# A two-stage kernel: the third block of the experts' up-projections cut in two, left-over products of two tiles side by side, and four weight buffers

## The edit

The rows of the two up weights (w1 and w3 of an expert, 682 together) are laid out as 704 columns instead of 768: the gate's 341 units in three blocks, with the up product's units 320 to 340 (padded to 32 columns) in the free part of the gate's third block, then the up product's first 256 units in two blocks, and its units 256 to 319 as 64 left-over columns. Of two tiles the left-over products go to the lower and the upper half of the output rows of one PSUM bank, one after the other in the program (`left_over`). VectorE's one product per tile becomes three smaller ones (`whole_units`, `left_units`). The scaled weights and the transposed tokens have four buffers instead of two; ScalarE makes them two tiles ahead instead of one, and TensorE's down product and VectorE's scaling of the output come two tiles behind instead of one. The down product's third block contracts 96 rows instead of 128. ScalarE copies 704 columns per tile instead of 768.

```diff
--- before.py
+++ after.py
@@ -23,6 +23,10 @@
 HID = 341
 HID_CHUNKS = -(-HID // 128)
 HID_WIDE = 128 * HID_CHUNKS
+WHOLE_UNITS = 128 * (HID // 128)
+SPLIT_UNIT = WHOLE_UNITS + 64
+UNITS = WHOLE_UNITS + 96
+UP_COLS = 2 * WHOLE_UNITS + 128 + 64
 LN_EPS, RMS_EPS = 1e-5, 1e-6
 MASKED = -1e30
 ALL_TOKENS = BATCHES * TOKENS
@@ -109,7 +113,7 @@
         eps_ident = sb("eps_ident", [128, 128])
         wq_rot = sb("wq_rot", [128, HEADS, HEAD_DIM])
         wk = sb("wk", [128, 2, KV_HEADS, HEAD_DIM])
-        w13e = sb("w13e", [128, EXPERTS, 2 * HID_WIDE])
+        w13e = sb("w13e", [128, EXPERTS, UP_COLS])
         w2e = sb("w2e", [128, EXPERTS, HID_CHUNKS, DIM])
         minus_half = sb("minus_half", [128, PER_GROUP])
         ln_eps = sb("ln_eps", [128, PER_GROUP])
@@ -204,14 +208,16 @@
         tile_in = first_space[:, 0:UNROLL * ROW].rearrange("p (u c) -> p u c", u=UNROLL)
         table_diag = first_space[:, UNROLL * ROW:UNROLL * ROW + 2 * CHOICES * TILES_PER_CHOICE].rearrange(
             "p (t n) -> p t n", t=2)
-        w13 = hid[:].rearrange("p c n -> p (c n)")[:, 0:4 * HID_WIDE].rearrange("p (u n) -> p u n", u=2)
+        w13_more = sb("w13_more", [128, 2, UP_COLS])
+        w13 = [hid[:].rearrange("p c n -> p (c n)")[:, UP_COLS * n:UP_COLS * (n + 1)] for n in range(2)]
+        w13 += [w13_more[:, n, :] for n in range(2)]
         expert_out = rope_q[:].rearrange("p r n -> p (r n)").rearrange("p (u c) -> p u c", u=UNROLL)
         tile_row = sb("tile_row", [1, CHOICES * TILES_PER_CHOICE], I32)
         tile_expert = sb("tile_expert", [1, CHOICES * TILES_PER_CHOICE], I32)
         zero_rows = sb("zero_rows", [128, DIM])
         list_pads = sb("list_pads", [128, LISTS, ROW])
 
-        tokT = sb("tokT", [128, 2, 128])
+        tokT = sb("tokT", [128, 4, 128])
         expert_space = probsT[:].rearrange("p h n -> p (h n)")
         act_g, hhT = (expert_space[:, 2 * n * HID_WIDE:2 * (n + 1) * HID_WIDE].rearrange("p (u n) -> p u n", u=2)
                       for n in range(2))
@@ -684,28 +690,30 @@
             def weights(n, u):
 
                 expert = act.value_load(tile_expert[0:1, bass.ds(n, 1)], min_val=0, max_val=EXPERTS - 1)
-                if since(n, 2):
-                    act.wait_ge(S("u_psum"), n - 1)
-                act.activation(w13[:, u % 2, :], w13e[:, bass.ds(expert, 1), :].rearrange("p e n -> p (e n)"),
+                if since(n, 4):
+                    act.wait_ge(S("left_psum"), n - u % 2 - 2)
+                act.activation(w13[u % 4], w13e[:, bass.ds(expert, 1), :].rearrange("p e n -> p (e n)"),
                                ACT.Copy, scale=norm2[:, 0:1]).then_inc(S("weights_done"), 1)
 
             def columns(n, u):
                 act.wait_ge(S("tokT_psum"), n + 1)
-                if since(n, 2):
-                    act.wait_ge(S("u_psum"), n - 1)
-                act.copy(tokT[:, u % 2, :], pa[u % 2][:, 0:128]).then_inc(S("tokT_done"), 1)
+                if since(n, 4):
+                    act.wait_ge(S("left_psum"), n - u % 2 - 2)
+                act.copy(tokT[:, u % 4, :], pa[u % 2][:, 0:128]).then_inc(S("tokT_done"), 1)
 
             def expert(n, u):
-                if not (isinstance(n, int) and n == TILES - 1):
-                    weights(n + 1, u + 1)
+                more = not (isinstance(n, int) and n >= TILES - 2)
+                if more:
+                    weights(n + 2, u + 2)
                 act.wait_ge(S("g_psum"), n + 1)
                 if since(n, 2):
                     act.wait_ge(S("hh_done"), n - 1)
                 act.activation(act_g[:, u % 2, :], pb[u % 2][:, 0:HID_WIDE], ACT.Silu).then_inc(S("g_done"), 1)
-                if not (isinstance(n, int) and n == TILES - 1):
-                    columns(n + 1, u + 1)
-            weights(0, 0)
-            columns(0, 0)
+                if more:
+                    columns(n + 2, u + 2)
+            for n in range(2):
+                weights(n, n)
+                columns(n, n)
             tiles(act, expert)
 
         @block.vector
@@ -1048,13 +1056,21 @@
                 dve.wait_ge(S("table_psum"), n + 1)
                 dve.tensor_copy(table[:], pb[n][0:1, 0:CHOICES * TILES_PER_CHOICE]).then_inc(S("tables_done"), 1)
 
-            def expert(n, u):
+            def whole_units(n, u):
                 dve.wait_ge(S("g_done"), n + 1)
                 dve.wait_ge(S("u_psum"), n + 1)
                 if since(n, 2):
                     dve.wait_ge(S("e_psum"), n - 1)
-                dve.tensor_tensor(hhT[:, u % 2, :], pb[2 + u % 2][:, 0:HID_WIDE], act_g[:, u % 2, :], ALU.mult
-                                  ).then_inc(S("hh_done"), 1)
+                dve.tensor_tensor(hhT[:, u % 2, 0:WHOLE_UNITS], pb[2 + u % 2][:, 0:WHOLE_UNITS], act_g[:, u % 2, 0:WHOLE_UNITS],
+                                  ALU.mult)
+                dve.tensor_tensor(hhT[64:96, u % 2, WHOLE_UNITS:], pb[u % 2][96:128, WHOLE_UNITS:HID_WIDE],
+                                  act_g[64:96, u % 2, WHOLE_UNITS:], ALU.mult).then_inc(S("whole_done"), 1)
+
+            def left_units(n, u):
+                side = slice(64 * (u % 2), 64 * (u % 2) + 64)
+                dve.wait_ge(S("left_psum"), n - u % 2 + 2)
+                dve.tensor_tensor(hhT[0:64, u % 2, WHOLE_UNITS:], pb[3][side, WHOLE_UNITS:HID_WIDE],
+                                  act_g[0:64, u % 2, WHOLE_UNITS:], ALU.mult).then_inc(S("hh_done"), 1)
 
             def scale_out(n, u, turn, choice):
 
@@ -1068,24 +1084,28 @@
                 dve.tensor_copy(token[:, u:u + 1], tile_in[:, u, ROW_TOKEN:ROW_TOKEN + 1]
                                 ).then_inc(S("token_done"), 1)
 
-            def turn(i, choice, count=UNROLL):
+            def turn(i, count=UNROLL, choice=None):
                 for u in range(count):
                     n = UNROLL * i + u
-                    expert(n, u)
-                    if u >= 1:
-                        scale_out(n - 1, u - 1, i, choice)
-                    elif since(n, 1):
-
-                        scale_out(n - 1, UNROLL - 1, i - 1, choice)
-
-            turn(0, 0)
+                    of = choice if choice is not None else int(n - 2 >= TILES_PER_CHOICE)
+                    whole_units(n, u)
+                    if u % 2:
+                        left_units(n, u)
+                    if since(n, 2):
+                        scale_out(n - 2, (u - 2) % UNROLL, i if u >= 2 else i - 1, of)
+                    if u % 2 == 0:
+                        left_units(n, u)
+
+            turn(0)
             with dve.Fori(1, CHANGE_TURN) as i:
-                turn(i, 0)
-            turn(CHANGE_TURN, 0)
-            with dve.Fori(CHANGE_TURN + 1, WHOLE_TURNS) as i:
-                turn(i, 1)
-            turn(WHOLE_TURNS, 1, LAST_TILES)
-            scale_out(TILES - 1, LAST_TILES - 1, WHOLE_TURNS, 1)
+                turn(i, choice=0)
+            for i in range(CHANGE_TURN, CHANGE_TURN + 2):
+                turn(i)
+            with dve.Fori(CHANGE_TURN + 2, WHOLE_TURNS) as i:
+                turn(i, choice=1)
+            turn(WHOLE_TURNS, LAST_TILES)
+            for n in range(TILES - 2, TILES):
+                scale_out(n, n % UNROLL, WHOLE_TURNS, 1)
 
         @block.tensor
         def _(pe):
@@ -1303,26 +1323,36 @@
                 return pe.value_load(tile_expert[0:1, bass.ds(n, 1)], min_val=0, max_val=EXPERTS - 1)
 
             def up(n, u):
+                weights, tokens = w13[u % 4], tokT[:, u % 4, :]
                 pe.wait_ge(S("weights_done"), n + 1)
                 pe.wait_ge(S("tokT_done"), n + 1)
                 if since(n, 2):
                     pe.wait_ge(S("g_done"), n - 1)
+                    pe.wait_ge(S("whole_done"), n - 1)
                 for c in range(HID_CHUNKS):
-                    last = pe.matmul(pb[u % 2][:, cols(c)], w13[:, u % 2, cols(c)], tokT[:, u % 2, :], start=True, stop=True)
+                    last = pe.matmul(pb[u % 2][:, cols(c)], weights[:, cols(c)], tokens, start=True, stop=True)
                 last.then_inc(S("g_psum"), 1)
-                if since(n, 2):
+                if u % 2 and since(n, 2):
                     pe.wait_ge(S("hh_done"), n - 1)
-                for c in range(HID_CHUNKS):
-                    last = pe.matmul(pb[2 + u % 2][:, cols(c)], w13[:, u % 2, cols(HID_CHUNKS + c)], tokT[:, u % 2, :], start=True, stop=True)
+                for c in range(2):
+                    last = pe.matmul(pb[2 + u % 2][:, cols(c)], weights[:, cols(HID_CHUNKS + c)], tokens, start=True, stop=True)
                 last.then_inc(S("u_psum"), 1)
+
+            def left_over(u):
+                for side in range(2):
+                    of = (u - 1 + side) % 4
+                    last = pe.matmul(pb[3][64 * side:64 * side + 64, WHOLE_UNITS:HID_WIDE], w13[of][:, UP_COLS - 64:],
+                                     tokT[:, of, :], start=True, stop=True)
+                last.then_inc(S("left_psum"), 2)
 
             def down(n, u, e):
```

(27 more changed lines are left out.)

## The computation

```python
HID = int(8 / 3 * C)          # 341, C = 128
...
probs = jax.nn.softmax(flat @ router_w.T, axis=-1)
tp, ti = jax.lax.top_k(probs, TOPK)          # TOPK = 2 of NE = 8
...
for e in range(NE):
    hh = jax.nn.silu(flat @ w1[e].T) * (flat @ w3[e].T)      # 341 inner units
    out = out + weights[:, e:e + 1] * (hh @ w2[e].T)
return x + out.reshape(Bx, Tx, Cx)
```

## The kernel as it stood

| | us |
|---|---|
| median of 3 runs | 1403.28 |
| lowest and highest | 1402.14, 1404.52 |
| the profiled execution | 1403.08 |
| its span | 1401.3 |
| PE busy in the span | 1312.5 (94%) |
| ACT, DVE, POOL busy | 1091.6, 924.8, 1006.3 |
| mean granted clock of TensorE, share of full speed | 0.981 |

### Its profile

How to read it: one execution, slowest core, us unless ns; L and a number is a source line. 1 busy time by engine, 2 the same in 40 slices (tenths; PEclk the granted TensorE clock), 3 DMA queues, 4 the chain that set the end, 5 groups by cost and what they waited for, 6 DMA issues and landing times.

```text
span 1401.3 us, 43820 instructions
## 1 busy us (share of the span) xinstructions
PE 1312.5 (94%) x11300; PEld 1091.6 (78%) x11301; DVE 924.8 (66%) x3178; ACT 1091.6 (78%) x2955; POOL 1006.3 (72%) x1146
## 2 busy tenths in 40 slices
PE   6999999999999999999998299999999999999996
PEld 4676666666666666666675199999999999999996
DVE  4788888888888888888888334444444444444443
ACT  2698989898989898989897277777777777777774
POOL 2368787877777777777876757777777677777776
PEclk9999999999999999999999599999999999999998
DMA  2721111111111111121201244444444544444443
GB/s 103 239 57 65 49 64 49 64 49 64 49 62 51 64 49 64 49 66 48 66 33 38 69 64 63 62 61 64 62 61 64 75 65 61 62 63 61 61 63 38
DMA packets 124177, 89.83 MB, mean 64 GB/s; under 512 B 17264, under 2 KB 111088, under 8 KB 123888
## 3 DMA queue, kind: packets, MB, share of 16 engines
q0 software_dynamic: 47072, 35.03, 18.2%
q1 hardware_dynamic: 76208, 53.23, 13.0%
q10 hardware_dynamic: 864, 1.19, 0.2%
HBM read 41.75 MB, written 47.64 MB: 64 GB/s over the span
## 4 chain that ended last, share of the span: by engine, by line
PE 45%; POOL 30%; issue 14%; DVE 7%; ACT 2%; DVEq 1%; DMA 1%; POOLq 0%; ACTq 0%; SPq 0%
POOL sorted L505 15%; PE pb L1311 13%; PE pb L1316 12%; PE pa L1324 6%; PE pb L1324 6%; POOL rstd L451 2%; PE pa L1333 2%; POOL rstd L421 2%; POOL rrms L428 2%; POOL ln_rstd L460 2%; POOL adj_eps L407 2%; PE pa L1181 2%; DVE stats L769 2%; DVE agg_gram L781 1%; POOL minus_mean L459 1%
## 5 line engine op out<-in xcount | busy, mean ns | idle before, releaser
L530 POOL DMA_INDIRECT out<-rope_q,token x270 | 420.1, 1556 | 167.5 <-issue 126.0
L689 ACT ACTIVATE hid<-w13e,attention_pack 128x768 f32 x270 | 252.5, 935 | 139.3 <-issue 134.4
L1056 DVE TENSOR_TENSOR probsT<-pb,probsT 128x384 f32<-128x384 f32 x270 | 150.6, 558 | 287.3 <-ACT probsT L704 274.0
L505 POOL DMA_INDIRECT sorted<-rows,slot x248 | 241.7, 975 | 84.8 <-issue 82.5
L1311 PE MATMUL pb<-tokT,hid 128*128 128x128 f32 x1620 | 229.7, 278 | 1.1 <-ACT tokT L696 1.0
L1316 PE MATMUL pb<-tokT,hid 128*128 128x128 f32 x1620 | 225.8, 276 | 0.0
L1311 PEld LDWEIGHTS pb<-tokT,hid 128*128 128x128 f32 x1620 | 203.6, 193 | 6.1 <-issue 1.9
L1316 PEld LDWEIGHTS pb<-tokT,hid 128*128 128x128 f32 x1620 | 203.5, 193 | 0.0
L601 ACT ACTIVATE probs<-pb,neg_max 128x128 f32<-128x128 f32 x512 | 182.3, 406 | 0.4
L1181 PE MATMUL pa<-gnn_pack,hid 128*128 128x128 f32 x1024 | 122.8, 278 | 8.3 <-ACT hid L575 8.3
L1181 PEld LDWEIGHTS pa<-gnn_pack,hid 128*128 128x128 f32 x1024 | 116.7, 192 | 17.2 <-ACT hid L575 17.2
(11 more groups left out here) (206 smaller groups left out, 2666.2 us busy)
## 6 DMA issues: line engine op xcount, KB each, us to landing
probs<-sorted SPq DMA_DIRECT2D x270, 66.0 KB, 2.0
xs<-in_x SPq DMA_DIRECT2D x32, 256.0 KB, 2.6
adj_in<-in_adj SPq DMA_DIRECT2D x32, 256.0 KB
out<-xs SPq DMA_DIRECT2D x32, 256.0 KB, 2.2
out<-rope_q,token POOLq DMA_INDIRECT x270, 3.3
sorted<-rows,slot POOLq DMA_INDIRECT x248, 2.3
w13e<-in_w13e SPq DMA_DIRECT2D x1, 3072.0 KB, 14.2
out<-zero_rows SPq DMA_DIRECT2D x1, 2048.0 KB, 23.0
```

Of the source, the lines that this page charges most:

```text
L505: pool.indirect_dma_start(t["sorted"][:], bass.IndirectOffsetOnAxis(ap=slot_of(d)[:, n, k:k + 1], axis=0), rows_of(d)[:, n, :], None).then ...
L530: pool.indirect_dma_start(t["out"][:], bass.IndirectOffsetOnAxis(ap=token[:, u:u + 1], axis=0), expert_out[:, u, :], None, compute_op=ALU. ...
L689: act.activation(w13[:, u % 2, :], w13e[:, bass.ds(expert, 1), :].rearrange("p e n -> p (e n)"), ACT.Copy, scale=norm2[:, 0:1]).then_inc(S ...
L1056: dve.tensor_tensor(hhT[:, u % 2, :], pb[2 + u % 2][:, 0:HID_WIDE], act_g[:, u % 2, :], ALU.mult).then_inc(S("hh_done"), 1)
```

## Forecast, written ahead of the run

The prediction took TensorE to bound the second stage; its terms summed as 1403.3 - 28 (places saved) + 2 (stage edges), about 1377 us, range 1371 to 1392 us.

## On the chip

Change in run time: +0.77%.

| | before | after |
|---|---|---|
| median, us | 1402.76 (4 runs) | 1414.08 (4 runs, 1413.36 to 1414.65) |
| span of the profiled execution, us | 1401.3 | 1412.4 |
| mean granted clock of TensorE | 0.981 | 0.978 |

The kernel became slower: the ratio is 1.0077, with a 95% interval from 1.0064 to 1.0089.

The account below looks back on a forecast made before the run.

Parts of the forecast that it names:

- a gain of 30 us: Second stage, TensorE: 18 record places a tile instead of 19, saving at most 270 x 0.1115 = 30 us.
- TensorE bounds the stage: Second stage: 19 matmul records a tile without gap, 0.1115 us each, 2.12 us a tile, 572 us for 270 tiles.
- Four half-width records take two places: Left-over up products of two tiles: the 64-column halves run at the same time, giving 18 places a tile, 2.01 us.
- The price read from attention: Attention product with 32 columns: 32 records in 1.08 us, 26 ns a record, a quarter of 0.1115.
- If the overlap is only partial: Left-over pair standing alone between full products: it takes three places and the saving is 15 us.
- the strongest way to a slower kernel: Left-over pairs: halves run serially, switching costs one more place per pair, 15 us; 1420 us with edges; slower had chance 0.06.
- The other engines keep up: Second stage, at 2.01 us a tile: ScalarE's copy shrinks about 8%, VectorE gains some 0.4 us, GpSimd stays just under.
- The deeper order costs one or two us: Start and end of the second stage: the deeper order adds one or two us.

## Review

### Why the prediction was wrong

The prediction named 1377 us, 26 us faster. Measured were 1414.08 us, 11 us slower (ratio 1.0077, 1.0064 to 1.0089), outside the stated range of 1371 to 1392 us. A place is here the 0.1115 us that one full-width matmul record holds TensorE.

**The main cause.** The left-over products of two tiles, 64 columns each, were to run side by side in two places, where the same work took four places before. They do run side by side. But a group of half-width products between full-width ones costs 0.30 us once, for going to half width and back: in one pair of tiles of the changed kernel the up product's places end at 1120.39 us, the pair starts 0.09 us later, its two pairs of records start 0.16 us apart instead of 0.11, the transpose starts 0.21 us behind the second of them, and the down product 0.17 us behind the transpose. With two places of work the pair costs 0.52 us; four full-width records cost 0.446. So a gain of 30 us (135 pairs x 0.223) turned into a loss of about 10 us (135 x 0.074). With the same products made at full width, and nothing else touched but where VectorE reads them, the kernel took 1405.3 us instead of 1414.1. The split into work and crossing is shown by two kernels: with the pair made twice in one group, the second pair added 0.22 us, just the two places; with both products in the same half the group grew by 0.21 us, so the overlap was real. Against the full-width kernel, and with each kernel's places of work taken off, the crossing comes to 0.30, 0.29 and 0.28 us in the three kernels with half width. What TensorE does in that time the runs do not separate; in the trace the group's first weight load starts only with its first product, where a full-width record's starts 0.11 us ahead of it. The Trainium skill says in "TensorEngine Tiling (Array Packing)", section "Key Properties", that changing the tiling mode drains TensorE, while tiles of one mode load and multiply in parallel. The runs agree with both halves of it: the way in and back cost 0.30 us, and the two halves' products overlapped.

Step by step:

- *TensorE bounds the stage, at 0.1115 us a record with no gap, 2.12 us a tile.* Right in the main: in the changed kernel the steady chain of waits is TensorE alone too. But 2.12 us is a tile between two edges of the loop; with the edges the mean before was 2.14 to 2.15 us.
- *Four half-width records take two places, as the attention product's 32-column records take a quarter place each.* This is the step that failed. The price read from attention was taken from the first start to the last start inside a long group, 32 records in 1.08 us, and so held nothing of the way in or out. It is right as a marginal price (0.22 us for a second pair) but not for a group of four records. In the trace of before the transpose behind attention's last record (L1259, at 664.95 us) already started 0.20 us after that record's start, a sign of such a crossing that was not used:

```profile
...
663.94 1.08 PE L1249 MATMUL pb<-probsT,v 128*32 128x128 f32 x32 [0.16 <-issue]
664.95 0.66 PE L1259 MATMUL pa<-early_pack,rsum_wide 128*128 128x128 f32 x4
...
```

- *If the overlap is only partial, the pair takes three places and saves 15 us.* Mis-sized: it takes 0.52 us, 4.7 places. The case in which a change of width costs an extra place per pair was named as the strongest way to a slower kernel, at 1420 us, but with products worked off one after the other, which they are not, and with a chance of only 0.06.
- *The other engines keep up.* Right. ScalarE's copy fell to 882 ns (6% rather than 8%), VectorE got 120 / 270 = 0.44 us more a tile (0.4 was said), GpSimd's additions stayed at 1557 ns. None of them holds TensorE in the steady stretch: at full width the tile takes 2.119 us, 19 places and nothing more.
- *The deeper order costs one or two us at the start and the end of the stage.* The start gained 2.7 us instead, for a reason that was not looked into, the end's cost was too small, and the middle was missed. Three things came with the order two tiles deep:
  - A stall where the tiles change lists: a tile's tokens are now turned two tiles ahead of their products instead of one, and a load's buffer comes free a tile later, so the loads run ahead by two tiles less. SyncE issues eight pad stores for 8 us there, waits for them, and asks for the next tile only at 1098.97 us; TensorE waited 4.64 us, where its longest wait before the change was 0.62, and then worked at a granted clock of 0.50 for some 4.5 us. Ten tiles around it took 6.4 us more than before. With the pad stores spread over seven tile loads the wait fell to 0.46 us and the ten tiles to 23.06 us from 28.93 (median 1409.7 instead of 1414.1 us).
  - A longer end: from the last Silu to the end of the span 16.5 us instead of 13.1, and 16.4 to 16.8 in the other kernels with the deeper order. After the last up product there are now three down products instead of two. VectorE scales the output of the third tile from the end only behind the last tile's products, at 1398.75 us, 2.9 us after the last Silu's start (1395.88), where before it did so at 1387.55 us, 0.7 us ahead of it (1388.22). The last three additions of GpSimd, 1.86 us apart, start behind that scaling.
  - A gain that was not foreseen: the loop's edges, which cost the kernel before some 0.2 us every eight tiles, no longer show. Ten tiles take 21.19 us at full width against 21.4 or 21.6 before, about 7 us over the stage. It hid most of what the half width lost, so that the steady stretches of before and after look alike (2.147 and 2.154 us a tile in tiles 9 to 129). Whether the two more buffers or the order does this was not separated.

The sum closes: +1.7 us before the first tile (first stage, not touched; it varies by 3 us over the profiled kernels), -2.7 in the first tiles, +2.3 in the steady ones (+9.0 for the half width, -6.7 for the loop's edges, both against the kernel with full-width products), +6.4 at the change of lists and +3.4 at the end make 11.1 us, the difference of the two spans. With full-width products and spread pad stores together the kernel took 1397.7 us, 0.9968 of before (0.9957 to 0.9979): the two named costs were what made the change a loss.

The end's rows before, VectorE's scaling of the third tile from the end and GpSimd's first and last of the three additions:

```profile
...
1387.55 0.35 DVE L1066 TENSOR_SCALAR rope_q<-pa,probs 128x128 f32<-128x128 f32 x1 [0.17 <-PE pa L1324]
...
```

```profile
...
1388.75 1.55 POOL L530 DMA_INDIRECT out<-rope_q,token  x1 [0.56 <-issue]
...
1392.62 1.55 POOL L530 DMA_INDIRECT out<-rope_q,token  x1 [0.30 <-issue]
```

The same after, with the last left-over group of PE and the products behind it:

```profile
...
1396.22 0.44 PE L1344 MATMUL pb<-tokT,hid 128*64 128x128 f32 x4
1396.59 0.94 PE L1354 MATMUL pa<-w2e,probsT 128*128 x6
1397.37 0.83 PE L1354 MATMUL pb<-w2e,probsT 128*128 x6
...
```

```profile
...
1398.75 0.35 DVE L1082 TENSOR_SCALAR rope_q<-pa,probs 128x128 f32<-128x128 f32 x1
...
```

```profile
...
1399.95 1.55 POOL L536 DMA_INDIRECT out<-rope_q,token  x1 [0.72 <-DVE token L1084]
...
1403.67 1.55 POOL L536 DMA_INDIRECT out<-rope_q,token  x1 [0.30 <-issue]
```

From the last addition's start to the end of the span it is 8.7 us both times (1401.3 - 1392.6 and 1412.4 - 1403.7), so what the end lost, it lost ahead of that addition. That the order of VectorE's work causes the loss is read from these rows; no run with another order was made.

### What to carry to other kernels

Packing small products side by side pays only in groups: here a group had to save more than 0.30 us, and one pair of 64-column products saves 0.22. Read the price of such a form from a group as short as the planned one, with its neighbours' waits, not from the mean of a long group. Whoever deepens a software pipeline shortens the lead of the loads that feed it, by one tile for each tile that their use moves ahead and by one for each tile that their buffers come free later (here two in all), and should look at the one place where the load queue has other work.

### What the runs showed of the hardware

- TensorE, from full width to 64-column halves and back, with float32: 0.30 us once per group (0.52 us for a pair less 0.22 for its work), 0.29 with eight records in the group and 0.28 with four in the same half. It lies on both sides, so the transpose behind the group shows up with 0.26 us in the chain of waits instead of 0.11. It is not the transpose's doing: at the end of the stage, where a down product follows the group at once, its six records take 0.78 us to the next product's start (1396.59 to 1397.37) instead of 0.67.
- 64-column products in the two halves run side by side even as one pair: 0.37 us for the group in different halves, 0.58 us in the same half.
- Contracting 96 rows instead of 128 in the down product's third block changed nothing: six records still take 0.67 us.
- After a wait of 4.64 us the granted clock was 0.50, its lower level: six records took 1.49 us instead of 0.83. Waits of 0.46 and 0.65 us at the same place, with the pad stores spread, left it at 1.00.
